# Upward products moved towards the last batch, and the first expert's gathers transposed one by one

**Trace summary.** One profiled execution on the slowest core, in us unless ns is written; L12 is line 12 of the kernel. 1 busy time (PEld: TensorE's weight loads), 2 busy tenths in 40 slices (PEclk: granted clock), 3 DMA queues, 4 the chain that ended last, 5 costly groups with the idle time before them and its releaser, 6 DMA issues.

```text
span 329.5 us, 5043 instructions
## 1 busy us (share of the span) xinstructions
PE 281.9 (86%) x1758; PEld 247.0 (75%) x1758; DVE 246.1 (75%) x603; ACT 149.9 (45%) x283; POOL 153.4 (47%) x181
## 2 busy tenths in 40 slices
PE   0998889997999989992796629699999999999990
PEld 1887668785788768881474419599999999999990
DVE  3268963969668795759877939989897887979730
ACT  1663346245275444483016413366465655656400
POOL 5444260241564227367104382429882745645271
PEclk9999999999999999998778567999999999999997
DMA  7959603000050001400000020446574767653042
GB/s 234 365 176 380 256 1 130 1 0 0 0 193 0 0 0 45 147 32 33 2 0 32 0 72 3 162 162 159 170 195 138 196 194 223 188 179 38 0 53 23
DMA packets 14038, 34.45 MB, mean 105 GB/s; under 512 B 1664, under 2 KB 9664, under 8 KB 11968
## 3 DMA queue, kind: packets, MB, share of 16 engines
q1 hardware_dynamic: 10176, 29.41, 25.1%
q0 software_dynamic: 3712, 4.72, 9.1%
q10 hardware_dynamic: 128, 0.03, 0.1%
HBM read 28.89 MB, written 5.28 MB: 104 GB/s over the span
## 4 chain that ended last, share of the span: by engine, by line
PE 52%; DVE 27%; DMA 5%; issue 4%; ACT 4%; POOL 3%; SPq 3%; ACTq 1%; POOLq 0%; DVEq 0%
PE bank L825 23%; PE bank L1108 13%; DVE dense L1385 5%; PE bank L927 5%; DVE dense L1252 3%; DVE dense L1386 3%; DMA x<-in_x 3%; DVE dense L1392 3%; PE bank L990 2%; PE bank L1085 2%; POOL out L554 2%; PE bank L943 2%; DVE dense L1372 1%; PE bank L1138 1%; SPq L324 1%
## 5 line engine op out<-in xcount | busy, mean ns | idle before, releaser
L554 POOL DMA_INDIRECT out<-eo,slot x24 | 36.6, 1527 | 41.0 <-DVE eo L1540 33.9
L779 ACT ACTIVATE hs_all<-bank 128x288 f32<-128x288 f32 x64 | 26.3, 411 | 33.0 <-PE bank L825 33.0
L825 PE MATMUL bank<-xT_hi,w_hi 128*128 128x288 f32 x128 | 39.7, 310 | 1.0 <-DVE xT_lo L1528 1.0
L825 PE MATMUL bank<-xT_hi,w_lo 128*128 128x288 f32 x128 | 38.9, 304 | 0.0
L825 PE MATMUL bank<-xT_lo,w_hi 128*128 128x288 f32 x128 | 38.6, 302 | 0.0
L927 PE MATMUL bank<-keep 128*128 128x256 f32 x128 | 36.5, 424 | 0.0
L544 POOL DMA_INDIRECT xg<-xf_s,slot x24 | 28.8, 1201 | 16.3 <-issue 6.6
L1108 PE MATMUL bank<-hs_hi_all,w_hi 128*128 128x288 f32 x112 | 34.6, 309 | 0.0
L825 PE MATMUL bank<-xhT,dense 128*128 128x256 f32 x144 | 33.8, 394 | 0.0
L1108 PE MATMUL bank<-hs_hi_all,w_lo 128*128 128x288 f32 x112 | 33.1, 295 | 0.0
L1108 PE MATMUL bank<-hs_lo_all,w_hi 128*128 128x288 f32 x112 | 33.0, 295 | 0.0
(11 more groups left out here) (224 smaller groups left out, 649.9 us busy)
## 6 DMA issues: line engine op xcount, KB each, us to landing
wraw<-in_w SPq DMA_DIRECT2D x16, 1024.0 KB, 5.5
dense<-da_s SPq DMA_DIRECT2D x8, 512.0 KB, 4.6
dense<-in_in_projT SPq DMA_DIRECT2D x1, 1160.0 KB, 7.2
keep<-in_up SPq DMA_DIRECT2D x1, 1024.0 KB, 9.4
keep<-in_down SPq DMA_DIRECT2D x1, 1024.0 KB, 11.9
xf_s<-xf SPq DMA_DIRECT2D x4, 256.0 KB, 2.1
out<-shn SPq DMA_DIRECT2D x4, 256.0 KB, 2.2
x<-in_x SPq DMA_DIRECT2D x2, 256.0 KB, 6.2
```

The costliest lines, as they stand in the source:

```text
L554: gp.indirect_dma_start(out, bass.IndirectOffsetOnAxis(ap=rows_of(t, c), axis=0), eo[0:SUBS[c], t % 2, c, :], None, compute_op=ALU.add)\
L779: act.activation(hs[:, f, 0:n], pH[f % 3][:, 0:n], ACT.Silu).then_inc(s["hs_ready"], 1)
L825: ins = pe.matmul(out_, l, r, start=(n == 0), stop=(n == len(pairs) - 1))
```

**Old kernel.**

- median of 3 runs: 331.07 us
- the profiled execution's own time, and its span: 331.31 us, 329.5 us
- busy share of the span: PE, DVE, ACT, POOL: 86%, 75%, 45%, 47%
- batch 3: its scans begin, its rows xf are stored: 149.28 us, 179.42 us
- first expert: gathers issued from, third one has landed: 187.58 us, 193.29 us
- its transpositions begin, its products begin: 193.43 us, 197.22 us
- second expert's products begin: 217.22 us

**Computes.**

```python
# x: (4, 256, 256) f32; 1024 tokens of 256 channels
xn = layernorm(x)
# part 1: a Mamba2 block and a mixture of 8 experts, top 2 of 8 per token
h  = mamba2(rmsnorm(xn, w_mamba)) + xn
xf = rmsnorm(h, w_moe)
h  = h + sum over the 2 chosen experts e of  wt_e * (w2[e] @ silu(w1[e] @ xf))   # w1: 1024x256, w2: 256x1024
# part 2: a dense FFN of all tokens, from xn alone
u  = square(relu(xn @ up_w))                 # 256 -> 1024, the upward products
y  = u @ down_w + (xn @ expert_weight) * (sum of the 2 largest of xn @ gate_w)   # the downward products
out = x + h + layernorm(y)
```

**Modification.**

- The pairs of upward products (and their relus and squares) made ahead, at the end of the batch before, go from 4 for each batch to 4, 3, 2 and 0 for batches 0 to 3. The rest are made at the start of their own batch; for the last batch, two pairs come ahead of the first heads and two between heads.
- The squares of the last batch go from GpSimd to ScalarE. Its downward products are distributed anew over places further on. The product with expert_weight comes after the last relu of its batch.
- The loop over batches 0 to 2 is written out on TensorE and ScalarE too.
- The first expert's gathers have a semaphore each. Each is transposed as it lands, its two channel halves into two banks, and the first three tiles of hidden products go by channel half.
- The FFN's sums and statistics of the last batch stand ahead of the split of the first expert's rows.
- The overflow tables are computed in two parts, behind VectorE's preparation of the second and of the third expert, and what uses them comes one expert later.

```diff
 
         gathered = [s["gathered0"], s["gathered1"]]
+        first_in = [s["first0"], s["first1"], s["first2"]]
         LASTB = BATCH - 1
+        AHEAD = (PAIRS, 3, 2, 0)
 
         def batches(eng, body):
 
-            with eng.Fori(0, LASTB) as b:
-                body(b, False)
-            body(LASTB, True)
+            for b in range(BATCH):
+                body(b, b == LASTB)
 
         def x_tile(b, half):
...
             for b in range(BATCH):
                 i, last = b + 1, b == LASTB
                 if not last:
+                    for q in range(AHEAD[b], PAIRS):
+                        square(b, q)
                     dt_mid(chain, i)
...
                 norm_pow(b + 1, rssm[:], ssq[:], s["ssq_ready"], s["rssm_ready"])
-                if not last:
+                if not last and AHEAD[i]:
                     square(i, 0)
 
...
                 if not last:
-                    for q in range(1, PAIRS):
+                    for q in range(1, AHEAD[i]):
                         square(i, q)
 
...
                 if t > 1:
-                    gp.wait_ge(gathered[t % 2], 16 * NSUB * (t // 2))
                     gp.wait_ge(s["xT_ps"], KD * (t - 1))
                 for c in range(NSUB):
                     gp.indirect_dma_start(xg[0:SUBS[c], t % 2, c, :], None, xf_s,
                                           bass.IndirectOffsetOnAxis(ap=rows_of(t, c), axis=0))\
-                        .then_inc(gathered[t % 2], 16)
+                        .then_inc(gathered[t % 2] if t else first_in[c], 16)
 
             def scatter(t):
...
-                if t == 0:
+                if t == 1:
                     overflow_tables()
             for par in range(2):
-                gp.wait_ge(gathered[par], 16 * NSUB * NE // 2)
+                gp.wait_ge(gathered[par], 16 * NSUB * (NE // 2 - 1 + par))
 
...
+            def square_last(q):
+
+                act.wait_ge(s["relu_ready"], PAIRS * LASTB + q + 1)
+                uq = u[:, 2 * q:2 * q + 2, :].rearrange("p a t -> p (a t)")
+                act.activation(uq, uq, ACT.Square).then_inc(s["sq_last"], 1)
+
...
                 i = b + 1
                 if not last:
+                    for q in range(AHEAD[b], PAIRS):
+                        relu(b, q)
                     copy_T(i, False)
                     decays(i)
                 else:
                     for c in range(2):
                         w1_round(0, c)
+                    for q in range(2):
+                        relu(b, q)
+                        square_last(q)
                     for c in range(2):
                         w2_round(0, c)
+                    for q in range(2, PAIRS):
+                        relu(b, q)
+                        square_last(q)
                 act.wait_ge(s["fn_ready"], HALF * b)
-                copy_down(b, 0)
                 if not last:
+                    copy_down(b, 0)
                     decays_out(i)
                     copy_down(b, 1)
...
-                    relu(i, 0)
-                    relu(i, 1)
+                    for q in range(min(2, AHEAD[i])):
+                        relu(i, q)
                 for half in range(HALF):
...
-            copy_down(LASTB, 1)
+            for half in range(HALF):
+                copy_down(LASTB, half)
...
-            BETWEEN = (1, 1, 2, 2, 2, 2, 2, 1)
-            MEANWHILE = (2, 1, 0, 5)
-
-            def ffn_down(half, f):
+            BETWEEN = ((2, 4, 4, 3), (3, 4, 5, 4), (3, 4, 5, 4), (0, 0, 2, 1))
+            MEANWHILE = (3, 5, 1, 1, 0, 3)
+
+            def ffn_down(b, half, f):
+                if half == 0:
+                    if b == LASTB:
+                        pe.wait_ge(s["sq_last"], f // 2 + 1)
+                    else:
+                        pe.wait_ge(s["sq_ready"], PAIRS * b + f // 2 + 1)
                 ins = pe.matmul(pW[half][:, 0:D], tok(u, f, half), wdn[:, f, :], start=(f == 0), stop=(f == KU - 1))
                 if f == KU - 1:
...
 
-                at = KU + sum(MEANWHILE[:j])
+                at = sum(BETWEEN[LASTB]) + sum(MEANWHILE[:j])
                 for half, f in downs[at:at + MEANWHILE[j]]:
-                    ffn_down(half, f)
+                    ffn_down(LASTB, half, f)
+            assert sum(BETWEEN[LASTB]) + sum(MEANWHILE) == len(downs)
+
+            def ffn_expert(b):
+
+                pe.wait_ge(s["relu_ready"], PAIRS * (b + 1))
+                for half in range(HALF):
+                    ins = product(pW[half][:, D:2 * D], [(tok(xnT, k, half), wexp[:, k, :]) for k in range(KD)])
+                ins.then_inc(s["wexp_ps"], 1)
 
             def out_product(places, ks):
...
                 i = b + 1
 
-                pe.wait_ge(s["relu_ready"], PAIRS * (b + 1))
-                for half in range(HALF):
-                    ins = product(pW[half][:, D:2 * D], [(tok(xnT, k, half), wexp[:, k, :]) for k in range(KD)])
-                ins.then_inc(s["wexp_ps"], 1)
-
-
+                for q in range(2) if last else range(AHEAD[b], PAIRS):
+                    ffn_up(b, q)
                 pe.wait_ge(s["xdt_ready"], HALF * (b + 1))
-                pe.wait_ge(s["sq_ready"], PAIRS * (b + 1))
                 n = 0
                 if not last:
-                    n = KU * HALF - sum(BETWEEN)
+                    enter(i)
+                    ffn_expert(b)
+                    n = KU * HALF - sum(BETWEEN[b])
                     for half, f in downs[:n]:
-                        ffn_down(half, f)
-                    enter(i)
+                        ffn_down(b, half, f)
 
                 for hd in range(0, NH, 2):
...
                             .then_inc(s["y_ps"], 1)
-                    more = 2 if last else BETWEEN[hd] + BETWEEN[hd + 1]
+                    if last and hd < 4:
+                        ffn_up(b, 2 + hd // 2)
+                    if last and hd == 4:
+                        ffn_expert(b)
+                    more = BETWEEN[b][hd // 2]
                     for half, f in downs[n:n + more]:
-                        ffn_down(half, f)
+                        ffn_down(b, half, f)
...
                     out_product(pO_last, range(KI // 2))
+                    meanwhile(0)
                     pe.wait_ge(s["g_ready"], 2 * (b + 1))
                     out_product(pO_last, range(KI // 2, KI)).then_inc(s["o_ps"], 1)
+                    meanwhile(1)
                     early_ranks()
                     gated_squares(b)
-                    meanwhile(0)
+                    meanwhile(2)
                 else:
                     pe.wait_ge(s["hT_ready"], KD * (i + 1))
...
                 if not last:
-                    ffn_up(i, 0)
-                    ffn_up(i, 1)
-                    ffn_up(i, 2)
+                    for q in range(min(3, AHEAD[i])):
+                        ffn_up(i, q)
 
                 pe.wait_ge(s["h1_ready"], HALF * (b + 1))
                 to_channels(tB, h1).then_inc(s["h1T_ps"], 1)
                 if not last:
-                    ffn_up(i, 3)
+                    for q in range(3, AHEAD[i]):
+                        ffn_up(i, q)
                     state_gram(i)
                     pe.wait_ge(s["dat_ready"], i + 1)
                 if last:
-                    meanwhile(1)
+                    meanwhile(3)
...
                 pe.wait_ge(s["otab_ready"], 5)
-                pe.wait_ge(s["eo_ready"], NSUB * 2)
+                pe.wait_ge(s["eo_ready"], NSUB * 3)
                 product(oslots, [(atlane[:, n, :], otab[:, n, :]) for n in range(2 * TILES)])\
                     .then_inc(s["otab_ps"], 1)
...
 
-            pe.wait_ge(gathered[0], 16 * NSUB)
-            for k in range(KD):
-                x_T(0, 0, k, SUBS, k > 0)
+            def first_x_T():
+
+                for c, n in enumerate(SUBS):
+                    pe.wait_ge(first_in[c], 16)
+                    for k in range(KD):
+                        ins = pe.transpose(pX_first[k][:, c * P:c * P + n], xg[0:n, 0, c, k * P:(k + 1) * P],
+                                           ident[0:n, 0:n])
+                        if c == NSUB - 1:
+                            ins.then_inc(s["xT_ps"], 1)
+
+            def first_hidden():
+
+                for k in range(KD):
+                    pe.wait_ge(s["xT_lo_ready"], k + 1)
+                    pe.wait_ge(s["w1_lo_ready"], k + 1)
+                    x_hi, x_lo = xT_hi[:, 0, k, :], xT_lo[:, 0, k, :]
+                    for f in range(3):
+                        hi, lo = [w1(w, 0, k)[:, f * P:(f + 1) * P] for w in (w_hi, w_lo)]
+                        for m, (l, r) in enumerate([(hi, x_hi), (hi, x_lo), (lo, x_hi)]):
+                            ins = pe.matmul(pH[f][:, 0:NTOK], l, r, start=(k == 0 and m == 0),
+                                            stop=(k == KD - 1 and m == 2))
+                        if k == KD - 1:
+                            ins.then_inc(s["hid_ps"], 1)
+
...
                 par = t % 2
+                if t == 0:
```

(75 more changed lines are left out.)

**Forecast.** Bounds: batches 0 to 2 a VectorE-ScalarE-TensorE chain, last batch VectorE's scans, first expert gathers and VectorE, other experts TensorE. Terms -1 + 2 - 2 - 1 - 2 - 1.5 - 1 = -6.5, less 1 for overlap: -5.5, so 325.5 us, range 321.5 to 329.

**After the run.** Change in run time: +1.1%.

The kernel takes 335.14 us (median of 4 runs, 333.22 to 335.45) against 330.99 us before (330.89 to 331.51): the ratio is 1.011, with a 95% interval of 1.007 to 1.015. It is slower by about 1%. Ratios here are worked out from the single times of both kernels and not from the two medians, and an execution over 1.5% above the fastest of its kernel is left out of them. The profiled execution took 335.13 us, with a span of 333.4 us and a mean granted clock of 0.926.

The account below looks back on a forecast made before the run.

Parts of the forecast that it names:

- clock term: First expert: half of the first products at a low clock may go, -1 us.
- gathers transposed one by one: First expert: two of three gathers transposed before the third lands; of 3.79 us to the first product about 1.9 stay, -2.
- later overflow tables: First expert: 2.8 us of VectorE's overflow work leaves the waits on xT_lo, half may return in experts 1 and 2, -1.5.
- pairs taken from their ends: Ends of batches 0 to 2: removing upward pairs gives little, 0.5 us for each of batches 1 and 2, together -1.
- pairs and squares put into the scans: Scans of batches 1 and 2: TensorE has only part of 15.0 us of waits to fill, +2 us.
- Squares beside the scans: Batches 1 and 2: GpSimd's squares stand in the scans, counted with the moved pairs in one +2 us.
- squares moved to ScalarE: Last batch: a scan takes 1.46 us next to GpSimd's squares, 0.68 alone; about -2 us for the chain.
- shorter products: Last batch: a busier TensorE should keep its clock, shortening products between heads, -1 us.
- two pairs fit ahead of the first heads: Last batch: filling waits with four pairs costs nothing as long as two pairs (3.6 us) fit there.
- The way to slower: Whole kernel: 332 us if batch 2's ring is delayed and the overflow's work returns whole; chance of slower 0.06.
- the ring: Batch 2: two pairs and squares ahead of its scans might delay the ring by 4 us; part of the slower case.
- the overflow's work coming back in experts 1 and 2: Experts 1 and 2: half may return as lag, within the -1.5 us; returning whole is part of the slower case.

**Why the prediction was wrong.**

Forecast were 325.5 us (321.5 to 329) and a gain with a chance of 0.90; the kernel went from 330.99 to 335.14 us. The main cause is what the change does in batches 1 and 2: with their upward pairs back at the ends of the batches before, and the downward products spread as in batch 0, the kernel took 325.32 us, a ratio of 0.978 to the kernel before where the full change has 1.011. By these ratios that is 10.9 us, more than the whole loss. The profiled executions differ by 7.2 us, and 6.5 of these lie in batches 1 and 2.

- **First expert: right as a whole, with its clock term missed.** Forecast were -2 for gathers transposed one by one, -1.5 for the later overflow tables and -1 because half of the first products at a low clock might go, -4.5 in all. The stretch from the first gather to the end fell from 141.9 to 137.1 us, by 4.8, and this part alone on the kernel before took 325.99 us, ratio 0.983. The terms went otherwise. From the first gather's issue to the first product it took 6.9 us instead of 9.6, -2.8. TensorE's wait of 2.8 us behind VectorE's overflow work went whole, and 0.7 us of the 5.5 gained by the start of the second expert's products (29.6 to 24.1 us after the first issue) came back later. The clock gave nothing: the first expert's hidden products took 8.7 us before and 9.0 after. Two terms that gave more than forecast covered the one that gave nothing, so that the sum came out near is partly luck.

- **Batches 0 to 2: the step that failed.** The sum had -1 for the pairs taken from their ends and +2 for the pairs and squares put into the scans. The traces have +1.4, +3.6 and +5.6 us, +10.7 against +1. For batches 1 and 2, two effects were not in the sum at all, and one was mis-sized:
  - *The late eighth downward product.* The new distribution leaves 7 products ahead of the third pair of heads where it was 9. VectorE's in-order queue has the sum of the first token half, which needs all 8, ahead of the last scan, and so a filler became a dependence: 2.05 us of waiting in each of batches 1 and 2. With 4 products at each place instead, and nothing else, the kernel took 330.07 us, ratio 0.994 for 1.011. In the profiles the scans of batches 1 and 2 became 2.5 us shorter by it. What else the 5.6 us between the two ratios hold, no run separates.
  - *The clock.* The prediction saw that the products at a batch's end run only beside VectorE and ScalarE, and valued their removal at a small gain, with h1 of batch 2 "written at 141.82 us"; that is where its two writes begin, and they take 0.88 us. These products kept the clock. Without them TensorE idles 4.51 us at the end of batch 2, and the window behind it has a granted clock of 0.50, that is 1.2 GHz, where it was 1.00: eight transpositions in 1.95 us instead of 1.14. At batch 1's start a moved pair takes 3.46 us, and 1.89 with the clock kept. With unused products at the old places, and the moved pairs still moved, the kernel took 331.99 us, ratio 1.000: 3.7 us back by the ratios, for more work. By the Trainium skill, "TensorE: Matmul & The Clock Gate", Part 1, the array runs at half rate by default and activity releases it; the trace agrees (0.50 after the 4.51 us wait, 1.00 when the wait was filled).
  - *Squares beside the scans* were known to cost, and priced at part of +2. In batch 2 they add 0.8 and 0.7 us to two scans, in batch 1 0.4 to one. This is read from the trace; no run took the squares alone away. The Trainium skill, "SBUF — State Buffer", section "SBUF: two separate sides", has a VectorE operation with two SBUF inputs and a GpSimd operation that reads SBUF take turns on one port pair. The scans have two SBUF inputs, the squares read SBUF, and the trace agrees, with 1.20 us for 0.40 and 1.39 for 0.69.
  - These three do not add up exactly: where the clock is kept, scans and heads wait for one another elsewhere. With it kept, batches 1 and 2 are still 2.5 and 3.2 us longer than before, and the late product's 2.05 us lies in each.

- **Last batch: right in its mechanism, and its gain given back.** Forecast were -2 for the squares moved to ScalarE and -1 for shorter products. From the first scan to VectorE's last multiplication of decays it took 12.8 us instead of 17.0, -4.2, at a granted clock of 0.97 instead of 0.77 over the first 15 us. But 8 downward products now stand between the halves of the output product and ahead of the sums of squares, for which VectorE waits 3.28 us; the batch gained only 1.9. With these products behind the sums, the batch was 3.0 us shorter and the kernel took 332.37 us, ratio 1.002. The prediction asked whether two pairs fit ahead of the first heads (they did, with a wait of 0.27 us left) and not where the downward products went. Nor did it price what the last batch's pairs leave behind at the end of batch 2: with only these pairs moved, and the transpositions of the next batch and the product with expert_weight back at their old places, batch 3 was 1.6 us shorter than before and batch 2 1.3 us longer.

- **The way to slower** that was named was 332 us: the ring (the buffers that hold the scans' results until TensorE has used them) delayed by 4 us in batch 2, and the overflow's work coming back in experts 1 and 2. It was not what happened. The ring waits were 0.52 us in batch 2 and 0.53 in batch 1, and at most 0.7 us came back in later experts. The longest ring wait, 2.52 us, was in batch 0, whose pairs all stay ahead: there the transpositions of the next batch and the product with expert_weight now stand ahead of the first heads and ran at half speed.

- **The order of transpositions and expert product** had no term in the sum. In the change, the transpositions of the next batch come ahead of the downward products, and the product with expert_weight behind the wait for VectorE. With both put back, on top of the pairs for batches 1 and 2, the kernel took 324.44 us after 325.32: no difference beyond the intervals. At the new place these transpositions wait 1.14 us for VectorE, and in some executions the clock falls there. What decides in which executions it does, no run shows.

**What to carry to other kernels.**

Work that looks free because it runs beside a longer chain may hold up TensorE's clock for the short products of that chain; before it is moved, look at what runs right behind it and how long TensorE will stand idle. When filler products are distributed anew, count where each accumulation now ends, and look for its reader in the other engine's in-order queue: one product that slipped behind the next pair of heads made VectorE wait 2.05 us in each of two batches. A change with parts in separate stages is best timed part by part: here the first expert's part alone has a ratio of 0.983, which leaves a loss of about 3% (1.011 over 0.983) to the rest.

**What the runs showed of the hardware.**

More work made a kernel faster: 56 added matmul records with unused results took 3.7 us off by the ratios, 2.9 in the profiles.

The same instructions took 38.5, 39.6 and 41.1 us in batch 0 of three kernels that do not differ there. TensorE's timeline of its start, in the kernel after (41.1 us) and in the one with the last batch's sums of squares ahead of its downward products (38.5 us):

```profile
31.98 1.08 PE L856 MATMUL bank<-eye,xn 128*128 128x128 f32 x4 [1.14 <-DVE dense L1431]
32.86 1.06 PE L856 MATMUL bank<-eye,h 128*128 128x128 f32 x4
33.71 3.62 PE L845 MATMUL bank<-keep,xhT 128*128 128x256 f32 x8
```
```profile
30.95 0.63 PE L856 MATMUL bank<-eye,xn 128*128 128x128 f32 x4 [1.14 <-DVE dense L1431]
31.42 0.60 PE L856 MATMUL bank<-eye,h 128*128 128x128 f32 x4
31.86 1.89 PE L845 MATMUL bank<-keep,xhT 128*128 128x256 f32 x8
```

The wait ahead of them is 1.14 us in both; behind it the first goes at half speed and the second does not. In the third kernel (39.6 us, with four downward products after each pair of heads) the start is as in the second, and the clock is 0.50 at the end of the batch, from 68 to 72 us. A single profile of such a kernel can lie 2.6 to 3.8 us from its median (327.96 for 325.32, 332.88 for 330.07, 328.62 for 332.37).
